# A graph layer's edge pass: the last pair of groups gets a program of its own, with a group that needs no gather moved to the very end

**Profiler page.** The page is one execution under the profiler, slowest core; times in us unless marked ns, Lnnn a source line. Parts: engine busy times, 40 slices in busy tenths (PEclk is TensorE's granted clock), DMA queues, the critical chain, the costliest instruction groups (busy, mean ns, idle before and its releaser), DMA issues.

```text
span 1088.6 us, 21505 instructions
## 1 busy us (share of the span) xinstructions
PE 886.0 (81%) x5667; PEld 825.9 (76%) x5667; DVE 894.2 (82%) x3356; ACT 663.4 (61%) x2616; POOL 788.8 (72%) x845
## 2 busy tenths in 40 slices
PE   5995577887888788779897988888988888887874
PEld 3885476886888787769787887788877787787773
DVE  7876588788888888888988898889888978887884
ACT  3883554655766576657665667566656665666452
POOL 7774777777777777777777777777777777777750
PEclk9996768667787688866867687768677867777765
DMA  9974222323232323222323232223332323232220
GB/s 245 282 236 126 73 74 82 84 82 90 77 97 83 89 83 92 83 82 83 96 78 89 85 89 84 89 86 87 84 89 85 89 84 88 86 88 85 86 66 20
DMA packets 85546, 105.36 MB, mean 97 GB/s; under 512 B 27045, under 2 KB 67641, under 8 KB 85417
## 3 DMA queue, kind: packets, MB, share of 16 engines
q0 software_dynamic: 27616, 58.71, 19.1%
q1 hardware_dynamic: 56696, 45.01, 14.3%
q10 hardware_dynamic: 1104, 0.18, 0.1%
HBM read 90.95 MB, written 12.88 MB: 95 GB/s over the span
## 4 chain that ended last, share of the span: by engine, by line
POOL 54%; issue 20%; DVE 12%; PE 9%; DMA 2%; ACT 2%; DVEq 0%; SPq 0%; POOLq 0%; ACTq 0%
POOL gath L463 54%; DVE z L579 4%; PE agg_ps L1092 2%; DVE z L588 2%; PE pre_ps L1119 2%; PE agg_ps L831 2%; ACT gel L708 1%; DMA gath<-p_table,src_all 1%; PE agg_ps L1125 1%; PE oht_ps L1104 1%; DVE nt L566 1%; DVE z L533 1%; DVE nt L564 1%; DVE nt L562 1%; DMA onehot<-in_l_w 0%
## 5 line engine op out<-in xcount | busy, mean ns | idle before, releaser
L463 POOL DMA_INDIRECT gath<-p_table,src_all x767 | 724.0, 944 | 243.2 <-issue 230.4
L831 PEld LDWEIGHTS agg_ps<-onehot,gel 128*128 128x128 f32 x1664 | 258.5, 238 | 51.0 <-ACT gel L719 23.8
L831 PE MATMUL agg_ps<-onehot,gel 128*128 128x80 f32 x1664 | 267.2, 324 | 35.1 <-ACT gel L719 28.7
L719 ACT ACTIVATE gel<-z 128x512 f32<-128x512 f32 x208 | 130.9, 630 | 257.9 <-DVE z L588 255.5
L579 DVE SCALAR_TENSOR_TENSOR z<-z,nt,agg_ps 128x128 f32<-128x128 f32 x832 | 255.7, 341 | 1.9
L708 ACT ACTIVATE gel<-z 128x128 f32<-128x128 f32 x832 | 244.1, 299 | 20.4 <-DVE z L533 19.5
L818 PE MATMUL pre_ps<-win_q,edge_t 128*128 128x128 f32 x1664 | 244.7, 315 | 7.0 <-ACT edge_t L687 5.0
L818 PEld LDWEIGHTS pre_ps<-win_q,edge_t 128*128 128x128 f32 x1664 | 238.1, 231 | 8.6 <-ACT edge_t L687 8.6
L533 DVE TENSOR_TENSOR z<-pre_ps,gath 128x512 f32<-128x512 f32 x192 | 125.4, 681 | 104.4 <-DMA gath<-p_table,src_all 101.5
L708 ACT ACTIVATION_READ_ACCUMULATOR gel<-z 128x1 f32 x832 | 159.5, 192 | 0.0
L588 DVE TENSOR_TENSOR z<-z,agg_ps 128x512 f32<-128x512 f32 x208 | 142.7, 686 | 3.6
(11 more groups left out here) (118 smaller groups left out, 1027.7 us busy)
## 6 DMA issues: line engine op xcount, KB each, us to landing
edge_t<-in_rbf_t SPq DMA_DIRECT2D x104, 128.0 KB
gath<-p_table,src_all POOLq DMA_INDIRECT x767
x_u<-in_x SPq DMA_DIRECT2D x51, 121.0 KB
out<-out_u SPq DMA_DIRECT2D x51, 121.0 KB
x_s<-in_x SPq DMA_DIRECT2D x12, 512.0 KB, 6.4
win_q<-q_table SPq DMA_DIRECT2D x104, 40.0 KB
p_table<-gel SPq DMA_DIRECT2D x12, 256.0 KB, 4.2
q_table<-gel SPq DMA_DIRECT2D x12, 256.0 KB
```

Of the source, the lines that this page charges most:

```text
L463: pool.indirect_dma_start(out=gath[:, par, h, t, :], out_offset=None, in_=p_table, in_offset=bass.IndirectOffsetOnAxis(ap=(src_all[:, g * ...
L719: nc.scalar.activation(gel[:, h, t, :], z[:, par, h, t, :], ACT.Gelu)\
L831: ins = nc.tensor.matmul(win_ps[:, h, 0:WIN], gel[:, h, t, :], onehot[:, slot, t, :], start=(t == 0 and h == 0), stop=(t == GT - 1), skip_ ...
```

**Timings so far.**

| what | before |
|---|---|
| time, median of 3 runs | 1093.21 us (1091.12 to 1093.24) |
| the profiled execution's own time | 1090.49 us |
| its span | 1088.6 us |
| busy: TensorE / VectorE / ScalarE / GpSimd | 886.0 / 894.2 / 663.4 / 788.8 us |
| chain that ended last, largest shares | GpSimd 54%, issue 20%, VectorE 12%, TensorE 9% |
| last slices of 40, GpSimd busy tenths | ...7 7 7 7 5 0 |

**Computes.**

```python
h = relu(layernorm(x))
xf = layernorm(h @ ntm_w.T + ntm_b) * norm_g + norm_b
cat = concatenate((xf[src], xf[dst], edge_attr @ rtm_w.T + rtm_b))
m = gelu(layernorm(cat @ l1_w.T + l1_b) * ln_g + ln_b) @ l2_w.T + l2_b
out = x + segment_sum(m, dst) @ mtn_w.T
```

**Patch.** The virtual groups move by three, to 19, 31, ..., 103, so that the very last group is one. GpSimd gathers 768 tiles in place of 767 (the last group's one empty tile was left out before). The last pair gets its own program: group 103 is worked on first, then the last gathered group, 102, in two halves, each with squares, 12 root steps, normalisation and GELU of its own. Messages of 103 are added between the halves, those of 102 at the end. Result products read `acc` directly in place of a ScalarE copy, and the last two write to two buffers of pre_ps. In every pair the second place for virtual work on TensorE moves behind both groups' sums, and ScalarE's reading of it to the next pair, behind the copies of the sums.

```diff
-VIRTUAL = [12 * k + 16 for k in range(8)]
+VIRTUAL = [12 * k + 19 for k in range(8)]
...
+        def res_of(u, again):
+
+            if not again and u >= UNITS - 2:
+                return pre_ps[:, u % 2, 0:HID]
+            return res_ps
...
         def result_unit(pe, u, slot, again):
 
-            pe.wait_ge(acc_copied[again], u + 1)
-
-            if later(u, 1):
+            n = rows_of(u)
+            if again:
+                pe.wait_ge(acc_copied, u + 1)
+                lhs = acc_u[:, slot, 0:n]
+            else:
+                pe.wait_ge(agg_added, 2 * min(u + 2, PAIRS))
+                lhs = acc[:, u * UNIT:u * UNIT + n]
+
+            if later(u, 1) and (again or u < UNITS - 2):
                 pe.wait_ge(fin_ready[again], u)
...
                     for t in range(GT):
-                        if last and g * GT + t >= REAL_TILES:
-                            continue
...
-            def pair(p, par, first, warm, last):        # VectorE
-                if last:
-
-                    for h in range(2):
-                        add_gathered(p, par, h, warm)
-                        if h == 1:
-                            for before in range(2):
-                                add_sums(2 * p - 2 + before, before)
-                            for now in range(2):
-                                count_diagonal(2 * p + now, now, 2 * par + now)
-                        for n in range(NT_STEPS):
-                            rstd_step(p, par, h, n)
-                        normalise(p, par, h, False)
-                    if results:
-                        add_x_unit(dve, p - UNIT_LAG, 1 - par, 0)
-                    return
+            def last_pair():                            # VectorE
+
+                p, par = PAIRS - 1, 1
+                done = NT_STEPS * 2 * p
+                add_gathered(p, par, 1, True)
+                for h in range(2):
+                    add_sums(2 * p - 2 + h, h)
+                for h in range(2):
+                    count_diagonal(2 * p + h, h, 2 * par + h)
+                dve.wait_ge(ssum_ready, 2 * p + 1)
+                for n in range(NT_STEPS):
+                    root_step(done, n, 2 * GT, GT, ssum[:, par, 2 * GT:3 * GT])
+                dve.wait_ge(nt_step, done + NT_STEPS)
+                for a in range(2):
+                    scale(par, 1, a)
+                    shift(par, 1, a, 4 * p + a + 1)
+                if results:
+                    add_x_unit(dve, UNITS - 4, own_slot(UNITS - 4), 0)
+                for a in range(2):
+                    add_gathered(p, par, 0, True, [a])
+                    if a == 0:
+                        if results:
+                            add_x_unit(dve, UNITS - 3, own_slot(UNITS - 3), 0)
+                        add_last_messages(2 * p, 1)
+                    done += NT_STEPS
+                    dve.wait_ge(ssum_ready, 2 * p + 2 + a)
+                    for n in range(NT_STEPS):
+                        root_step(done, n, a * HALF, HALF, ssum[:, par, a * HALF:(a + 1) * HALF])
+                    dve.wait_ge(nt_step, done + NT_STEPS)
+                    scale(par, 0, a)
+                    shift(par, 0, a, 4 * p + a + 3)
+                add_last_messages(2 * p + 1, 0)
+                if results:
+                    for u in range(UNITS - 2, UNITS):
+                        add_x_unit(dve, u, own_slot(u), 0)
...
+            def last_pair():                            # ScalarE
+
+                p, par = PAIRS - 1, 1
+                act.wait_ge(agg_ready, 2 * p)
+                act.wait_ge(sum_ready, 4 * p + 2)
+                square(par, 1, range(GT)).then_inc(ssum_ready, 1)
+                for h in range(2):
+                    copy_sums(2 * p - 2 + h, h, True)
+                act.wait_ge(ssum_ready, 2 * p + 1)
+                for a in range(2):
+                    act.wait_ge(z_ready, 4 * p + a + 1)
+                    gelu_half(par, 1, a)
+                for a in range(2):
+                    act.wait_ge(sum_ready, 4 * p + 3 + a)
+                    square(par, 0, range(a * HALF, (a + 1) * HALF)).then_inc(ssum_ready, 1)
+                    if a == 0:
+                        last_sums(2 * p, 1)
+                    act.wait_ge(ssum_ready, 2 * p + 2 + a)
+                    act.wait_ge(z_ready, 4 * p + 3 + a)
+                    gelu_half(par, 0, a)
+                last_sums(2 * p + 1, 0)
...
                 for h in range(2):                      # TensorE, every pair
                     sums(2 * p + h, h, 2 * par + h, not first)
-                    if results and h == 0:
-                        part(p, 1)
...
+                if results:
+                    part(p, 1)
```

More of the change, by code:

```diff
@@ L73 @@
 assert UNITS == PAIRS
-VIRTUAL = [12 * k + 16 for k in range(8)]
+VIRTUAL = [12 * k + 19 for k in range(8)]
+assert all(g % 2 for g in VIRTUAL) and VIRTUAL[-1] == GROUPS - 1
 PARTS = 4 * len(VIRTUAL)
@@ L291, in bass_gnn_layer @@
         gathers_reset = sem("gathers_reset")
-        acc_copied = [sem("acc_copied"), sem("acc_copied_again")]
+        acc_copied = sem("acc_copied")
         res_ready = [sem("res_ready"), sem("res_ready_again")]
@@ L336, in store_unit, with copy_acc_unit @@
             sp.dma_start(out[bass.ds(u * UNIT, n), :], out_u[0:n, slot, :]).then_inc(o_out[again][slot], 16)
-        def copy_acc_unit(act, u, slot, again):
-            if not again:
-                act.wait_ge(agg_added, 2 * (min(u + 2, PAIRS) if isinstance(u, int) else u + 2))
+        def copy_acc_unit(act, u, slot):
             if later(u, 2):
-                act.wait_ge(res_ready[again], u - 1)
+                act.wait_ge(res_ready[1], u - 1)
             n = rows_of(u)
-            nc.scalar.activation(acc_u[:, slot % 2, 0:n], acc[:, bass.ds(u * UNIT, n)], ACT.Copy)\
-              .then_inc(acc_copied[again], 1)
-        def result_unit(pe, u, slot, again):
-            pe.wait_ge(acc_copied[again], u + 1)
-            if later(u, 1):
+            nc.scalar.activation(acc_u[:, slot, 0:n], acc[:, bass.ds(u * UNIT, n)], ACT.Copy).then_inc(acc_copied, 1)
+        def res_of(u, again):
+            if not again and u >= UNITS - 2:
+                return pre_ps[:, u % 2, 0:HID]
+            return res_ps
+        def result_unit(pe, u, slot, again):
+            n = rows_of(u)
[6 more added lines that the diff above has]
+            if later(u, 1) and (again or u < UNITS - 2):
                 pe.wait_ge(fin_ready[again], u)
-            n = rows_of(u)
-            nc.tensor.matmul(res_ps[0:n, :], acc_u[:, slot % 2, 0:n], mtn_t, start=True, stop=True)\
-              .then_inc(res_ready[again], 1)
+            nc.tensor.matmul(res_of(u, again)[0:n, :], lhs, mtn_t, start=True, stop=True).then_inc(res_ready[again], 1)
         def add_x_unit(dve, u, slot, again):
@@ L366, in add_x_unit @@
             n = rows_of(u)
-            nc.vector.tensor_tensor(out_u[0:n, slot, :], res_ps[0:n, :], x_u[0:n, slot, :], ALU.add)\
+            nc.vector.tensor_tensor(out_u[0:n, slot, :], res_of(u, again)[0:n, :], x_u[0:n, slot, :], ALU.add)\
               .then_inc(fin_ready[again], 1)
@@ L389, in parts_done, with over_pairs @@
             return [done.count(w) for w in "TYP"]
-        def over_pairs(eng, pair, unrolled):
+        def over_pairs(eng, pair, last_pair, unrolled):
             if unrolled:
-                for p in range(PAIRS):
-                    pair(p, p % 2, p == 0, p >= 2, p == PAIRS - 1)
-                return
[L397 to L403, removed]
+                for p in range(PAIRS - 1):
+                    pair(p, p % 2, p == 0, p >= 2)
+            else:
+                for p in range(HEAD_PAIRS):
+                    pair(p, p % 2, p == 0, p >= 2)
+                with eng.Fori(0, (PAIRS - HEAD_PAIRS - TAIL_PAIRS) // 2) as i:
+                    for j in range(2):
+                        pair(2 * i + (HEAD_PAIRS + j), j, False, True)
+                for p in range(PAIRS - TAIL_PAIRS, PAIRS - 1):
+                    pair(p, p % 2, False, True)
+            last_pair()
         def sources(sp, p, par):
@@ L419, in loads, with pair @@
                   .then_inc(q_in[h], 16)
-            def pair(p, par, first, warm, last):
+            def pair(p, par, first, warm, last=False):
                 for h in range(2):
@@ L437, in pass_sync @@
                 sources(sp, 0, 0)
-            over_pairs(sp, pair, results)
+            over_pairs(sp, pair, lambda: pair(PAIRS - 1, 1, False, True, True), results)
             if results:
@@ L446, in pass_gpsimd, with pair @@
         def pass_gpsimd(pool, results=False):
-            def pair(p, par, first, warm, last):
+            def pair(p, par, first, warm):
                 if not results:
@@ L468, in pair @@
                         ).then_inc(gathered[par][h][t // (GT // 2)], 16)
-            over_pairs(pool, pair, results)
+            over_pairs(pool, pair, lambda: pair(PAIRS - 1, 1, False, True), results)
         def msg_ps(h):
```

(163 more changed lines are left out.)

2 lines of the change are left out of this document (removed).

**Estimate beforehand.** GpSimd's gathers bound the pass up to group 99, then VectorE sets the end. A 3.8 us stall and a last pair of 38 us against 29.05 lose 12.5 us: 1105 us, range 1099 to 1111, chance of slower 0.92.

**After the run.** The kernel now needs 1.4% more time.

The change makes the kernel slower: 1107.24 us median (1106.04 to 1109.73) against 1093.22 us (1091.12 to 1093.41), ratio 1.0136 with a 95% interval of 1.0114 to 1.0157, so by some 1.4%. Run once more beside the experiments it took 1104.6 us against 1091.27 us, ratio 1.0123 (1.0106 to 1.0140). The span of the profiled execution is 1104.2 us against 1088.6 us.

The account below looks back on a forecast made before the run.

Parts of the forecast that it names:

- The pass up to group 99: Gathers on GpSimd, 767 started 1.249 us apart, bound the pass; group 99 should land at 1025 as before.
- The stall in pair 50: VectorE waits for group 101, landing 20.0 us behind 99 at 1044.97; pair 50 ends at 1057.9, 3.8 us lost.
- The first group of the last pair: Group 103 on VectorE: virtual add, squares, waiting messages, roots and normalisation in series, about 16 us.
- Two halves in series: Group 102 on VectorE: each half 6.4 us with a full 2.43 us root chain; about 3 us of waiting between.
- The shorter end: Last normalisation to last addition: about 6.5 us remain, near 4 less, from one message, no copies, two result buffers.
- the sum of the last pair: Last pair's steps summed along VectorE: 38 us together against 29.05 before.
- its losses: Last pair 9 us lost against the kernel before; 12.5 us with the stall in pair 50.
- the case in which the last pair takes 25 us: Strongest opposing case: ScalarE's and TensorE's waits hide behind VectorE's work, giving 1092.5 us; chance of faster 0.04, same 0.04.

**Why the prediction was right.**

The main cause: the change puts more steps behind the last gathers, one behind the other, on VectorE and on the work of ScalarE and TensorE that VectorE waits for there, and it makes VectorE start them later. With the virtual groups moved and nothing else the kernel took 1096.5 us, 5.1 us more than the kernel before run beside it; with the last pair's own program and nothing moved it took 1099.89 us, 8.5 us more; with both 13.3 us more. Moving the second virtual place alone cost nothing (1091.22 against 1091.42 us).

Where the time lies, from the trace of the kernel before and a second trace of the changed kernel, in which it took 1104.05 us (us; the parts add up to the spans' difference of 13.6):

| stretch | before | changed | difference |
|---|---|---|---|
| to the second add of group 99 | 1024.98 | 1025.80 | +0.8 |
| from there to the end of pair 50 | 29.14 | 34.05 | +4.9 |
| last pair, first group | 9.20 | 14.61 | +5.4 |
| last pair, second group (changed: two halves) | 9.24 | 15.16 | +5.9 |
| last normalisation to the last addition | 10.61 | 7.19 | -3.4 |
| last stores and the end | 5.43 | 5.39 | 0.0 |

The rows that end the two groups of the last pair, before (first two) and changed (last two):

```profile
1062.63 0.69 DVE L588 TENSOR_TENSOR z<-z,agg_ps 128x512 f32<-128x512 f32 x1
...
1071.87 0.69 DVE L588 TENSOR_TENSOR z<-z,agg_ps 128x512 f32<-128x512 f32 x1
```

```profile
1073.77 0.69 DVE L587 TENSOR_TENSOR z<-z,agg_ps 128x512 f32<-128x512 f32 x1
...
1088.93 0.69 DVE L587 TENSOR_TENSOR z<-z,agg_ps 128x512 f32<-128x512 f32 x1
```

From the end of pair 50 to the last addition VectorE was busy 16.3 us of 29.05 before and 19.1 of 36.96 after: of the 7.9 us that the last pair grew by, 2.8 are VectorE's own work and 5.1 are time in which it stood idle, for the most part waiting for ScalarE and TensorE. The granted clock of TensorE is 0.50 in this stretch in both kernels, the lower of its two levels (1.2 GHz), so the clock is no part of the difference.

- **The pass up to group 99 does not move.** Forecast: bound by the gathers, so nothing there changes. Held: they stay 1.249 us apart with the second virtual place moved alone and in the second trace of the changed kernel; the 0.8 us of the table lie ahead of the first gather (95.5 against 94.7). In the first profile of the changed kernel the gathers were 1.251 us apart, which put group 99 some 2 us later still; that did not recur.
- **The stall in pair 50.** Forecast: with group 100 gathered too, group 101 lands 16 gathers or 20.0 us behind 99, and 3.8 us are lost. Right in mechanism, short in size: 20.85 us lay between the two adds, pair 50 took 13.2 us from there in place of 12.9, and 4.9 us were lost. What the forecast left out is that the rows of group 101 would take longer to arrive than those of 99 (3.5 us after the start of the last gather, against 2.6). With the virtual groups back in their old places and the rest of the change kept the stall was gone: pair 50 ended 29.3 us behind the add of group 99, against 29.1 in the kernel before.
- **The first group of the last pair.** Forecast: about 16 us, in series. Measured: 14.6 from the end of pair 50 to the end of 103's normalisation, 1.4 less. VectorE waits 5.2 us in it for squares, copies and messages; in the kernel before the same messages were added behind the first group, without a wait (from 1064.43). With the messages taken behind the normalisation the kernel was only 1.7 us faster, since the squares alone still take 2.8 us of waiting and TensorE's sums of that group then wait in their turn.
- **Two halves in series.** Forecast: 6.4 us each, because the root chain does not shrink with the width, and about 3 us of waiting between them. Held: the second half took 6.2 us, the first 9.0 with its waits (2.8 and 0.4). A step of the root takes 0.16 to 0.18 us on 4, 8 and 16 columns (a few single ones longer), and the whole chain 2.4 us on 4 columns as on 8. From the changed kernel's second trace, on 16 and on 4:

```profile
1028.14 0.17 DVE L557 SCALAR_TENSOR_TENSOR nt<-nt 128x16 f32<-128x16 f32 x1
...
1080.03 0.16 DVE L557 SCALAR_TENSOR_TENSOR nt<-nt 128x4 f32<-128x4 f32 x1
```

The Trainium skill, "VectorE: DVE Perf Modes", section "The TRN2 errata", says that VectorE operations that read SBUF pay a fixed cost for each instruction, so that many small tiles pay it each time; the trace agrees, with 0.16 us on 4 columns and 0.17 on 16. With group 102 normalised whole, one chain in place of two, the kernel was 3.9 us faster.
- **The shorter end.** Forecast: near 4 us saved, from one message, no copies and two result buffers. Measured: 3.4, read from the traces; no run took these three apart. This is what the change gains, and it was outweighed.

The forecast of 12 us more (1105) came out at 14.0 in the first measurement and 13.3 in the second. The term that was short is the stall, by 1.1 us; the sum of the last pair, 38 us, was 1.0 too long. That these two nearly cancel is luck, and brings the total closer than its terms. The forecast was also loosely added: its terms for the last pair come to 38.3, its losses to 12.75 in place of 12.5, and from 1093.2 us that is 1106 in place of 1105; the case in which the last pair takes 25 us comes to 1092.9 in place of 1092.5. None of this changes the outcome.

**What to carry to other kernels.**

When a stage is fed by a steady stream, taking load off the last item of the stream puts that load back at an earlier place: look at what the consumer does with the stall there, and whether the consumer, not the stream, already sets the end (here, in the kernel before, VectorE took up the last gathered group at 1063.23, 11 us after its last gather had ended). Splitting the last item in halves cost 3.9 us here; it can pay only where the halves overlap on different engines by more than the split costs, and a chain of small dependent operations like this one (2.4 us on 4 columns as on 8) costs the same for a half as for a whole. Sum the consumer's own program, waits included, from the last stall to the end; that sum came within about 1 us here, and the waits were nearly half of it.

**What was not expected of the hardware.**

The rows of group 101 took longer to arrive than those of group 99, though the gathers themselves took GpSimd 0.94 us each. GpSimd's timeline of the changed kernel's second trace shows the last gather of both; VectorE began to add their rows at 1025.80 and 1046.65:

```profile
1023.21 0.94 POOL L469 DMA_INDIRECT gath<-p_table,src_all  x1 [0.30 <-issue]
...
1043.18 0.94 POOL L469 DMA_INDIRECT gath<-p_table,src_all  x1 [0.30 <-issue]
```

That is 2.6 and 3.5 us from the start of the gather. In four other profiles of kernels in which both groups are gathered it was 2.5 to 2.6 us for group 99 and 3.4, 3.6, 3.6 and 4.8 us for group 101. Ahead of group 101's last gather SyncE's timeline shows three loads of x, one and then two, where the pair before has one:

```profile
1038.88 0.33 SPq L331 DMA_DIRECT2D x_u<-in_x  x1
...
1039.64 0.73 SPq L331 DMA_DIRECT2D x_u<-in_x  x2
```

Between 1040 and 1044 us of the first profile the DMA engines moved 136 GB/s, against 111 in the same place one pair earlier. That these loads delay the gather is a guess from this; no run took them away, and they are not new with the change (the kernel before has them at 1037.92 and 1038.67). They cannot be all of it: the 3.4 to 4.8 us came with the same three loads, and with the virtual groups in their old places the very last gather, begun at 1053.47, was waited for until 1057.55, 4.1 us, with one load of x and one store beside it. The Trainium skill, "DMA: Bandwidth & Descriptors", section "SWDGE vs HWDGE vs iDMA", says that transfers issued by GpSimd and those issued by SyncE or ScalarE sit in different queues of each DMA engine, which takes turns among them; what is measured fits that, but no run here shows it.
